# Two reorderings in a metaformer layer: relu ahead of the high half of z on ScalarE, counts ahead of the last list tile on TensorE

## The edit

In the convolution ScalarE's relu of group k-6 (two parts) moves ahead of the high half of z of group k-7 and of the copy of its last columns for group k-8 (`zt16`). The order was v, z, w, x, zt, relu; it becomes v, w, x, relu, z, zt. In the routing TensorE keeps three of the four list tiles ahead of the counts, and the fourth comes behind the counts, ahead of the gate. No instruction is added or removed, and no wait changes.

```diff
@@ ScalarE, lead(k, u, stats_too)
-                g, on = gated(k, 7)
-                if on:
-                    act.wait_ge(s_clip, g + 1)
-                    wait(act, s_wmm, g - 1)
-                    wait(act, s_zc, g - 1)
-                    act.activation(ZD[0][:, o].rearrange("p a b -> p (a b)"), zk[:, o], ACT.Copy).then_inc(s_zh, 1)
                 g, on = gated(k, 9)
...
-                g, on = gated(k, 8)
-                if on:
-                    act.wait_ge(s_zl, g + 1)
-                    wait(act, s_wmm, g - 1)
-                    act.activation(ZT16[:, s], Z16[:, s, :, 0:CG, MAIN:UP], ACT.Copy).then_inc(s_zt, 1)
                 g, on = gated(k, 6)
                 if on:
                     for n, (a, b) in enumerate(PARTS_Z):
                         act.wait_ge(s_zmm, 2 * g + n + 1)
                         wait(act, s_zk, 2 * (g - 1) + n + 1)
                         act.activation(zr[:, a:b], z_ps[:, a:b, 0:3 * UP], ACT.Relu, scale=0.2).then_inc(s_zr, 1)
+                g, on = gated(k, 7)
+                if on:
+                    act.wait_ge(s_clip, g + 1)
+                    wait(act, s_wmm, g - 1)
+                    wait(act, s_zc, g - 1)
+                    act.activation(ZD[0][:, o].rearrange("p a b -> p (a b)"), zk[:, o], ACT.Copy).then_inc(s_zh, 1)
+                g, on = gated(k, 8)
+                if on:
+                    act.wait_ge(s_zl, g + 1)
+                    wait(act, s_wmm, g - 1)
+                    act.activation(ZT16[:, s], Z16[:, s, :, 0:CG, MAIN:UP], ACT.Copy).then_inc(s_zt, 1)
@@ TensorE of the routing, iteration(b, blk, q, s)
-                    for i in range(TB):
+                    for i in range(TB - 1):
                         list_tile(pe, b - 1, blk, (q - 1) % QB, i)
                 pe.wait_ge(s_dd, step(b, "mk"))
...
                 m.then_inc(s_p, 1)
+                if not isinstance(b, int) or b:
+                    list_tile(pe, b - 1, blk, (q - 1) % QB, TB - 1)
                 gate(b + 2, s)
```

## The computation

```python
y = _upfirdn2d_sep(x, up_filter, UP, 1, PADDING, float(UP * UP))
y = y + bias[None, :, None, None]
y = jnp.where(y >= 0, y, y * SLOPE) * GAIN
y = jnp.clip(y, -CLAMP, CLAMP)
y = _upfirdn2d_sep(y, down_filter, 1, DOWN, (0, 0, 0, 0), 1.0)
...
w, idx = _gate(x2, gate_w, gate_b)
flat_e = idx.reshape(-1)
oh = (flat_e[:, None] == jnp.arange(E)[None, :]).astype(jnp.int32)
pos = (jnp.cumsum(oh, axis=0) * oh).sum(-1) - 1
xb = jnp.zeros((E, CAP, DIM), x2.dtype).at[flat_e, pos].set(x_rep, mode='drop')
...
x = x + _L0_conv_ref(_ln_c(x), ...)
t = _to_tokens(x)
t = t + _L0_ffn_ref(_ln_t(t), ...)
```

## The kernel as it stood

| what | us |
|---|---|
| median of the runs | 6815.88 |
| convolution, to about | 3361 |
| routing, from there to about | 4250 |
| busy in the span: TensorE, VectorE, ScalarE, GpSimd | 5493.3, 4595.8, 3661.3, 4401.2 |
| high half of z, ScalarE L306, x512, mean | 1.239 |
| low half of z, GpSimd L247, x512, mean | 2.467 |
| relu, ScalarE L328, two per group: least, median, most | 0.513, 0.684, 0.861 |
| high halves of the last columns, ScalarE L322, one | 0.33 |

### Profiler output for the unedited kernel

One profiled execution on the slowest core, in us unless ns is written; L12 is line 12 of the kernel. 1 busy time (PEld: TensorE's weight loads), 2 busy tenths in 40 slices (PEclk: granted clock), 3 DMA queues, 4 the chain that ended last, 5 costly groups with the idle time before them and its releaser, 6 DMA issues. The chain is left out here.

```text
span 6816.3 us, 181297 instructions
## 1 busy us (share of the span) xinstructions
PE 5493.3 (81%) x64000; PEld 3856.2 (57%) x64001; DVE 4595.8 (67%) x8918; ACT 3661.3 (54%) x5995; POOL 4401.2 (65%) x3124
## 2 busy tenths in 40 slices
PE   2777777777777778788765555599999999999984
PEld 2666666666666666667655555355555555555544
DVE  6888888888888888877677777455454545445531
ACT  2666666666666666667566555444444444444431
POOL 3777777777777777789633333366666666666641
PEclk9999999999999999999866666699999999999996
DMA  6323323233232323222322222388888888888868
GB/s 135 88 78 87 86 79 88 78 88 87 78 88 78 88 77 88 70 68 76 101 100 101 97 92 95 108 175 177 177 173 172 172 171 174 174 175 175 175 128 323
DMA packets 851873, 824.25 MB, mean 121 GB/s; under 512 B 570418, under 2 KB 637106, under 8 KB 851764
## 3 DMA queue, kind: packets, MB, share of 16 engines
q1 hardware_dynamic: 727840, 507.73, 25.1%
q0 software_dynamic: 122304, 314.64, 22.8%
q10 hardware_dynamic: 1620, 0.64, 0.1%
HBM read 382.47 MB, written 440.40 MB: 121 GB/s over the span
## 5 line engine op out<-in xcount | busy, mean ns | idle before, releaser
L247 POOL TENSOR_TENSOR z<-z_leaky,z 128x1242 f16<-128x1242 f32 x512 | 1263.1, 2467 | 627.1 <-ACT z L306 627.1
L1338 POOL DMA_INDIRECT tokens<-e_y,e_scatter_ids x512 | 803.2, 1569 | 628.4 <-ACT e_y L1384 511.1
L306 ACT ACTIVATE z<-z_leaky 128x1242 f16<-128x1242 f32 x512 | 634.6, 1239 | 1053.2 <-DVE z_leaky L404 1043.0
L442 PE MATMUL z_ps<-c_up_cols_hi,v_hi 128*128 128x138 f16 (+1 forms) x5120 | 941.3, 229 | 0.0
L442 PE MATMUL z_ps<-c_up_cols_lo,v_hi 128*128 128x138 f16 (+1 forms) x5120 | 928.5, 224 | 0.0
L442 PE MATMUL z_ps<-c_up_cols_hi,v_lo 128*128 128x138 f16 (+1 forms) x5120 | 928.2, 224 | 0.0
L429 DVE SCALAR_TENSOR_TENSOR z_leaky<-z_ps,z_relu 128x828 f32<-128x828 f32 (+1 forms) x1024 | 770.5, 794 | 46.0 <-ACT z_relu L328 43.8
L1451 PE MATMUL e_h_ps<-e_xt_hi,e_w_hi 128*128 128x512 f16 x2048 | 777.2, 379 | 1.0 <-DVE e_xt_lo L1404 1.0
L1451 PE MATMUL e_h_ps<-e_xt_lo,e_w_hi 128*128 128x512 f16 x2048 | 777.2, 379 | 0.0
L1451 PE MATMUL e_h_ps<-e_xt_hi,e_w_lo 128*128 128x512 f16 x2048 | 777.2, 379 | 0.0
L442 PE MATMUL w_ps<-c_down_main_hi,z 128*128 128x64 f16 x8192 | 447.3, 194 | 396.1 <-DVE w_lo L420 380.9
(11 more groups left out here) (228 smaller groups left out, 16531.2 us busy)
## 6 DMA issues: line engine op xcount, KB each, us to landing
e_w_f<-w_dram SPq DMA_DIRECT2D x192, 512.0 KB, 5.6
normed_rows<-zeros SPq DMA_DIRECT2D x132, 576.0 KB, 4.8
tokens<-zeros SPq DMA_DIRECT2D x132, 512.0 KB, 4.8
x_ring<-x_dram SPq DMA_DIRECT2D x128, 512.0 KB, 4.1
out_dram<-out_sb SPq DMA_DIRECT2D x512, 128.0 KB, 2.0
normed_rows<-r_rows SPq DMA_DIRECT2D x28, 1152.0 KB, 4.3
r_xs<-out_dram SPq DMA_DIRECT2D x31, 1024.0 KB, 5.3
tokens<-r_xt SPq DMA_DIRECT2D x28, 1024.0 KB, 6.5
```

The lines of the kernel that those rows point to most:

```text
L247: pool.tensor_tensor(ZD[1][:, o].rearrange("p a b -> p (a b)"), zk[:, o], ZD[0][:, o].rearrange("p a b -> p (a b)"), ALU.subtract).then_in ...
L306: act.activation(ZD[0][:, o].rearrange("p a b -> p (a b)"), zk[:, o], ACT.Copy).then_inc(s_zh, 1)
L442: return pe.matmul(dst, a, b, start=first, stop=False, skip_group_check=True)
L1338: pool.indirect_dma_start(xtok, bass.IndirectOffsetOnAxis(ap=scatter_ids[:, s, t:t + 1], axis=0), yb[:, s, t], None, compute_op=ALU.add).t ...
```

## Expected

The prediction took a 6.4 us ring through TensorE to bound the convolution and ScalarE's in-order chain the routing. From 6816 us it took 160 for the routing and added 85 for the convolution: 6741 us, range 6665 to 6805.

## Timing with the edit

Change in run time: +5.0%.

The changed kernel takes 7159.82 us (median of 4 runs, 7155.98 to 7165.73), against 6815.38 us before (median of 4): ratio 1.0505, 95% interval 1.0486 to 1.0523. It is 344 us slower, where 6741 us was forecast. The profiled execution has a span of 7157.3 us.

A forecast was written before the change was run, and what follows sets the result against it.

The forecast's parts named there:

- the ring through TensorE: Convolution: rows down, columns down and up (4.3 us), second relu, high half of z, last-column copy; 6.4 us in every image.
- GpSimd's ring over two rounds: Convolution: GpSimd's ring, now with the relu in it, comes to about the same as 6.4 us.
- the last image would lose its lead: Convolution, last image: a group goes from 5.4 to 6.4 us, 60 us lost over 64 groups.
- The 85 us: Convolution's forecast loss: perhaps 25 us in the first seven images and 60 us in the last.
- up to 0.1 us of loss: Convolution, first seven images: no gain, perhaps 0 to 0.1 us lost for each of 448 groups, 25 us.
- The wait for the counts: Routing: VectorE waits 182 us for the counts, 6.7 to 7 us a batch; that wait goes.
- 6 us from each of 27 batches: Routing: the gain taken once ScalarE's in-order chain bounds, 160 us in all.
- the scores start 6.7 us earlier: Routing: scores that started at 3735.6 can start when ScalarE's table is loaded at 3728.9, 6.7 us earlier.
- the prediction had allowed 0.7: Routing: some of the 6.7 us returns, as GpSimd's low half of x falls on VectorE's first additions; 6 us taken.
- a ring of 6.65 us a group: Convolution, with waits between engines: 190 us lost, 150 saved in routing, 6856 us; slower by over 0.2% had chance 0.09.

## Looking back

### Why the prediction was wrong

**The main cause.** In the new order ScalarE's high half of z stands behind its high half of x, with the relu between them. That high half of x waits for GpSimd's normed x, which GpSimd makes only after the low half of the previous z, which waits for ScalarE's high half of the previous z. So every second round, the one with a high half of x, is a closed ring over ScalarE and GpSimd (from high z to low z, its corner product, normed x, high x, relu and the next high z): 1.39 + 3.08 + 0.43 + 1.30 + 0.53 + 1.14 = 7.87 us, where the kernel before took 6.3 us on average over a pair of rounds (12.65 us for two). The convolution alone lost 475 us: 7159.8 us with the whole change against 6685.2 us with the routing's half of it alone. Taking the high half of x behind the relu, with nothing else moved, brought the kernel from 7159.8 to 6754.9 us. Cutting the same ring on GpSimd, with normed x ahead of the low half of z and ScalarE's new order untouched, brought it to 6673.5 us. Both cuts leave the ring through TensorE alone, which the prediction took for the one that bounds, so the cause is shown and not only argued.

**The step that failed.** The prediction said that "GpSimd's ring over two rounds, now with the relu in it, comes to about the same" as 6.4 us a group. It gave no steps for that ring, and it does not mention the high half of x, which the diff does not move. That instruction had stood ahead of the relu before; by the move of its neighbour it came to stand ahead of the high half of z too. In the old order the high half of z stood ahead of it, so a late x could hold up only the next round's z and not its own. There is thus a ring over GpSimd that spans one round and not two, and two rounds together took 6.13 + 7.87 = 14.0 us, not 12.8.

**The size of it.** There are 256 long rounds (those with a high half of x), each 1.54 us over the old average of 6.33 (7.87 - 6.33): 394 us. The short rounds between them are 6.13 us, except 5 of the 28 from 1500 to 1900 us that took 7.6, which makes 6.39 on average and 16 us over 256. The last image had been faster than the rest by 0.9 us a group (6.33 - 5.43), and that is lost for 64 groups: 58 us. The sum is 468 us, and the convolution's end moved by 471.5 us. The old average is read from one pair of rounds, so that the two agree to 3 us is in part luck.

**The clock in the short rounds.** In the changed kernel TensorE waits 1.7 us for the low half of x and 1.2 us for the next rows down, within the long round. After such waits its granted clock sometimes falls from 2.4 to 1.2 GHz:

```profile
1540.00:1542.00 2.00, 0.91 (x6) 1.00 0.00 0
1542.00:1544.00 2.00, 1.58 (x39) 0.75 0.00 0
1544.00:1546.00 2.00, 2.00 (x27) 0.50 0.00 0
1546.00:1548.00 2.00, 2.00 (x28) 0.90 0.31 66
```

These windows of the changed kernel have TensorE's busy time and the granted clock; the engine had little to do from 1540 to 1542 us, then ran at 0.50, and this round took 7.6 us where most of its kind take 6.1. The same waits from 1526 to 1530 us were followed by no fall, and what decides it was not isolated. The Trainium skill, "TensorE: Matmul & The Clock Gate", section "HAM oscillation — how this bites in real kernels", tells of a matmul kernel whose waits for its operands make this clock fall again and again. The trace agrees that it falls in the middle of a kernel that waits, here in 5 of 28 short rounds.

**The low half of z.** The prediction took its 2.47 us as fixed. It became 3.01 us, because VectorE's clip of 0.81 us starts just ahead of it in the new order. With eight ninths of the clip left out it took 2.45 us again, and the long round 7.4 us. That is the share of this overlap in the ring, about 0.45 us. It did not come back as time: the kernel went only from 7159.8 to 7130.8 us, since more of the short rounds, 9 of 28 in place of 5, ran at the low clock.

**What was right.** The prediction added up a ring through TensorE (rows down, columns down, columns up, relu, high half of z, copy of its last columns) of 6.4 us, and the short rounds run on it at 6.12 us. That the last image would lose its lead was right too. The 85 us that the prediction charged for this ring can't be seen in the changed kernel, where the longer ring covers them. With the high half of x moved behind the relu, the convolution's end came 62.8 us later than with the old order (3420.7 against 3357.9 us), and about 50 us of that lie in the last image, where 60 were forecast. With normed x ahead of the low half of z on GpSimd, the last image lost its lead as well, but the first seven gained 0.17 us a group where up to 0.1 us of loss was forecast, and the end came 13.0 us earlier (3344.9). So this part of the sum was about right in one of these kernels and too high in the other. It was not what failed.

**The routing.** The wait for the counts did go. The prediction took 6 us from each of 27 batches; the routing got shorter by 132.7 us, 4.9 us each, and 133 us by itself (6685.2 against 6817.7 us). In one batch, the scores start 6.7 us earlier, as forecast, but from them to the next variance VectorE now takes 19.9 us (4016.56 to 4036.47) where it took 17.4 (3703.31 to 3720.67). So 2.5 us return where the prediction had allowed 0.7. Of these, 1.6 us are VectorE's addition behind the scores, which now meets GpSimd's low half of x and takes 2.02 us in place of 0.40. Where the rest comes from was not separated. This batch gains 4.1 us (28.2 in place of 32.3) and the average one 4.9.

**The other side.** The prediction named one way to a slower kernel, a ring of 6.65 us a group, for a loss of 190 us in the convolution, and gave a slower kernel a chance of 0.09. The direction came out, but with two and a half times the loss and on another ring.

### What to carry to other kernels

When instructions are reordered on an in-order engine, list every instruction that changes its neighbours, not only those that the diff moves. For each pair that newly stands one behind the other, follow the front one's wait back through all engines until it closes on itself. Then divide the ring's length by the number of rounds that it spans. A ring that spans one round instead of two has twice the price per round. And an instruction whose operand comes from a distant engine belongs behind those whose results others wait for: here 0.6 us of work in the wrong place cost over 400 us.

### What the runs showed of the hardware that was not expected

A VectorE clip of 0.81 us (fp32, one input, in place in SBUF) that starts 0.2 us ahead of a GpSimd subtraction makes that one 3.01 us long in place of 2.45. With eight ninths of the clip left out, so that it takes 0.23 us, the effect is gone. Where GpSimd was at work first, as in the kernel before, it was the clip that grew, to 1.29 us in the median and 1.66 at most (from 1500 to 2500 us). The Trainium skill, "SBUF — State Buffer", section "Who interferes with whom", says that a VectorE instruction in a mode that uses two ports, which an operation like the clip can enter, and GpSimd exclude each other from a shared pair of ports, and that the one that comes first keeps it to its end. Both traces agree. In the changed kernel the clip ran from 1506.16 to 1506.97, so 0.59 us of it were left when the subtraction began at 1506.38, and the subtraction was 0.56 us longer.

TensorE's granted clock need not move the time. In the kernel with the copy of the last columns put back it was 0.86 from 1400 to 2900 us, against 0.96 in the changed kernel, and the two took 7152.8 and 7159.8 us. With the copy put back both kinds of round are rings over ScalarE and GpSimd, of 8.1 and 6.1 us, and most short rounds took 5.9 to 6.1 us with the clock at 0.72 to 0.83 (some took 7.2, at 0.64). In the kernel with the short clip, a clock of 0.94 went with short rounds of 7.6 and 9 us, on a ring that runs through TensorE.
